# Graph attention over 8192 nodes on one Trainium2 core: context loaded by 64 rows per partition, the first strips and x issued from two queues

**Profiler page.** How to read it: one execution, slowest core, us unless ns; L and a number is a source line. 1 busy time by engine, 2 the same in 40 slices (tenths; PEclk the granted TensorE clock), 3 DMA queues, 4 the chain that set the end, 5 groups by cost and what they waited for, 6 DMA issues and landing times.

```text
span 1550.0 us, 28426 instructions
## 1 busy us (share of the span) xinstructions
PE 1380.2 (89%) x12334; PEld 1206.2 (78%) x12334; DVE 1309.7 (85%) x1181; ACT 650.4 (42%) x722; POOL 84.7 (5%) x212
## 2 busy tenths in 40 slices
PE   1000599999999999999999999999999999999998
PEld 0000588888888888888888888888888888888887
DVE  3644998989899899989898989999899998899881
ACT  0038444444444444444444444354444444444440
POOL 0004100000000000000000000000000000000000
PEclk6555899999999999999999999999999999999999
DMA  9998599898989898898989899888989898998860
GB/s 222 222 216 193 153 228 225 208 241 202 234 217 232 215 231 221 220 223 209 243 203 235 214 226 228 218 226 211 233 207 237 209 237 210 228 226 208 211 175 12
DMA packets 94033, 329.60 MB, mean 213 GB/s; under 512 B 20048, under 2 KB 44624, under 8 KB 61136
## 3 DMA queue, kind: packets, MB, share of 16 engines
q1 hardware_dynamic: 93904, 327.76, 86.0%
HBM read 319.29 MB, written 8.39 MB: 211 GB/s over the span
## 4 chain that ended last, share of the span: by engine, by line
PE 87%; SPq 7%; DVE 3%; ACT 2%; DMA 1%; issue 0%; POOL 0%; POOLq 0%; ACTq 0%; DVEq 0%
PE ps L342 29%; PE ps L339 29%; PE ps L340 29%; SPq L221 4%; SPq L239 3%; DVE X L586 1%; DMA T<-in_x_dram 1%; DVE strip L625 1%; ACT X L374 1%; DVE T L669 1%; ACT ps L367 0%; ACT strip L403 0%; SPq L233 0%; SPq L216 0%; PE pt L310 0%
## 5 line engine op out<-in xcount | busy, mean ns | idle before, releaser
L339 PE MATMUL ps<-X,T 128*128 128x257 f16 x4096 | 1115.1, 273 | 40.2 <-DVE T L669 40.2
L340 PE MATMUL ps<-X,T 128*128 128x257 f16 x4096 | 1112.5, 272 | 0.0
L342 PE MATMUL ps<-X,T 128*128 128x257 f16 x4032 | 1106.7, 274 | 0.0
L403 ACT ACTIVATE strip<-strip 128x2048 f32<-128x2048 f32 x256 | 488.9, 1911 | 494.3 <-DMA strip<-in_adj_dram 494.3
L669 DVE STREAM_TRANSPOSE T<-strip 128x2048 f32<-128x2048 f32 x256 | 589.2, 2302 | 74.5 <-PE ps L342 74.4
L625 DVE SCALAR_TENSOR_TENSOR strip<-tab,arow,strip 128x2048 f32<-128x2048 f32 x256 | 597.7, 2335 | 51.3 <-ACT strip L403 50.6
L339 PEld LDWEIGHTS ps<-X,T 128*128 128x128 f16 x4096 | 404.8, 99 | 91.5 <-issue 25.4
L340 PEld LDWEIGHTS ps<-X,T 128*128 128x128 f16 x4096 | 399.1, 97 | 61.2
L342 PEld LDWEIGHTS ps<-X,T 128*128 128x128 f16 x4032 | 390.9, 97 | 55.1
L384 ACT ACTIVATE xs<-ps,small 128x256 f32<-128x256 f32 x64 | 30.3, 474 | 157.7 <-DVE small L674 157.5
L291 POOL TENSOR_SCALAR small<-small 128x1 f32<-128x1 f32 x64 | 12.3, 192 | 1316.6 <-ACT xs L392 1316.6
(11 more groups left out here) (95 smaller groups left out, 284.8 us busy)
## 6 DMA issues: line engine op xcount, KB each, us to landing
strip<-in_adj_dram SPq DMA_DIRECT2D x1024, 256.0 KB, 4.7
xs<-in_L_gnn_context_dram SPq DMA_DIRECT2D x15, 1024.0 KB, 9.9
T<-in_L_gnn_context_dram SPq DMA_DIRECT2D x16, 512.0 KB, 19.2
X<-in_L_gnn_context_dram SPq DMA_DIRECT2D x16, 512.0 KB, 20.2
xs<-in_x_dram SPq DMA_DIRECT2D x64, 128.0 KB, 5.1
out_dram<-xs SPq DMA_DIRECT2D x64, 128.0 KB, 5.0
xs<-in_x_dram SPq DMA_DIRECT2D x8, 512.0 KB, 15.2
T<-in_x_dram SPq DMA_DIRECT2D x8, 512.0 KB, 14.8
```

The source lines that it names most:

```text
L339: nc.tensor.matmul(ps[o][:, 0:D + 1], hi, X16[:, jb, 0:D + 1], start=(jb == 0), stop=False)
L340: nc.tensor.matmul(ps[o][:, 0:D + 1], lo, X16[:, jb, 0:D + 1], start=False, stop=False)
L342: m = nc.tensor.matmul(ps[o][:, 0:D + 1], hi, X16[:, jb, D + 2:2 * D + 3], start=False, stop=(jb == JB - 1))
L403: nc.scalar.activation(s, s, ACT.Relu, scale=KEEP).then_inc(s_m, 1)
```

**Old kernel.**

| what | value |
|---|---|
| median of 3 runs | 1550.3 us (1550.2 to 1551.43) |
| the profiled execution | 1551.78 us |
| its span, first to last instruction | 1550.0 us |
| PE busy (matmul) | 1380.2 us, 89% |
| DVE busy | 1309.7 us, 85% |
| ACT busy | 650.4 us, 42% |
| granted TensorE clock, mean | 0.947 |
| HBM read | 319.29 MB, 211 GB/s over the span |

**Computes.**

```
in_fts = context @ W_common.T                      # context 8192x512, W_common 256x512
left  = in_fts @ w_left + b_left                   # one number per node
right = in_fts @ w_right + b_right
logits = left[:, None] + right[None, :]            # 8192x8192
logits = where(logits >= 0, logits, 0.2 * logits)
logits = where(adj <= 0, -inf, logits)
out = layernorm(x + relu(softmax(logits) @ x))     # x 8192x256, all fp32
```

**Modification.** It has these parts.

- Context: partition p gets the 64 consecutive rows from 64p, a chunk is 8 of them (16 KB on each partition), and one DMA over 128 partitions loads it, in place of four of 32. So r[p, j] belongs to another node: node 64p + j. The table's transpose writes with another stride. F, which scales x, needs the old layout, so one small DVE transpose makes rT from r.
- Strips 0 to 3 are issued ahead of x. Quadrants 0 and 1 of these strips and of x are issued by SP, quadrants 2 and 3 by ACT, from ACT's own queue, at the head of its program. ACT's strips wait for context chunk 5.
- x comes in five chunks (16, 16, 16, 8, 8 rows); the sums of squares take four rows at a time, into gw, and stand behind the four first keep.
- DVE does masked and transposed of strips 0 to 3 ahead of the scale (x_factors); masked of strips 4 to 7 now stand among the low parts, nine rows at a time, and transposed 4 to 6 follow one another.
- POOL makes the low parts of 28 rows, not 24, DVE of 36, and rows are taken in an order that mixes both.

```
-    NX = 4
+    XCH = [(0, 16), (16, 32), (32, 48), (48, 56), (56, 64)]
+    NX = len(XCH)
+    SW = 4
...
-    NPL = 24
-    XC = JB // NX
+    NPL = 28
+    NHI = 2
...
-        SS = sb("SS", [P, HB])
+        SS = sb("SS", [P, JB // SW])
+        rT = sb("rT", [P, JB])
...
+        order = []
+        for i in range(NPL // 4):
+            order += list(range(4 * i, 4 * i + 4))
+            order += list(range(NPL + i * (JB - NPL) * 4 // NPL, NPL + (i + 1) * (JB - NPL) * 4 // NPL))
+        when = {j: i for i, j in enumerate(order)}
...
+        def strip_quarter(queue, n, q):
+            queue.dma_start(strip[q * B:(q + 1) * B, n % NB, :],
+                            adj[n * B:(n + 1) * B, q * NQ:(q + 1) * NQ]).then_inc(s_adj[n % NB], 16)
+        def x_quarter(queue, c, q):
+            j0, j1 = XCH[c]
+            queue.dma_start(xrows(j0, j1 - j0)[q * B:(q + 1) * B, :, :],
+                            x[q * NQ + j0 * B:q * NQ + j1 * B, :].rearrange("(j p) d -> p j d", p=B)).then_inc(s_x[c], 16)
...
         @block.sync
         def _(sp):
             def load_strip(n):
-                b = n % NB
                 for q in (0, 2, 1, 3):
-                    sp.dma_start(strip[q * B:(q + 1) * B, b, :],
-                                 adj[n * B:(n + 1) * B, q * NQ:(q + 1) * NQ]).then_inc(s_adj[b], 16)
+                    strip_quarter(sp, n, q)
             def store(g):
                 sp.wait_ge(s_out, g + 1)
                 sp.dma_start(lctx0 if b == 0 else lctx, rows).then_inc(s_lc, 16)
             def load_context(c):
-                for q in (0, 2, 1, 3):
-                    rows = ctx_in[q * NQ + c * CT * B:q * NQ + (c + 1) * CT * B, :]
-                    sp.dma_start(cstage[c][q * B:(q + 1) * B, :, :],
-                                 rows.rearrange("(t p) k -> p t k", p=B)).then_inc(s_ctx[c], 16)
+                sp.dma_start(cstage[c], ctx_in.rearrange("(p j) k -> p j k", p=P)[:, c * CT:(c + 1) * CT, :]).then_inc(
+                    s_ctx[c], 16)
             sp.dma_start(W, w_common.rearrange("(p h) k -> p h k", p=P)).then_inc(s_w, 16)
             for c, v in enumerate((w_right, w_left)):
                 load_context(c)
             for c, v in enumerate((b_right, b_left)):
                 sp.dma_start(bias[:, c:c + 1], v.broadcast_to([P, 1])).then_inc(s_b, 16)
-            for c in range(NX):
-                if c == NX // 2:
-                    sp.wait_ge(s_dot, 2 * CT)
-                for q in (0, 2, 1, 3):
-                    r0 = q * NQ + c * XC * B
-                    sp.dma_start(xrows(c * XC, XC)[q * B:(q + 1) * B, :, :],
-                                 x[r0:r0 + XC * B, :].rearrange("(j p) d -> p j d", p=B)).then_inc(s_x[c], 16)
             sp.wait_ge(s_v, 2)
             for n in range(NB):
-                load_strip(n)
+                for q in (0, 1):
+                    strip_quarter(sp, n, q)
+            sp.wait_ge(s_dot, 2 * CT)
+            for c in range(NX):
+                for q in (0, 1):
+                    x_quarter(sp, c, q)
...
             for j in range(0, NPL, XB):
                 rows = xrows(j, XB)
-                pool.wait_ge(s_xh, j + XB)
+                pool.wait_ge(s_xh, when[j + XB - 1] + 1)
...
-            order0 = list(range(NPL, JB)) + list(range(NPL))
             for g in range(NG):
                 o = g % 2
                 pe.wait_ge(s_t, (g + 1) * SG)
                 if g >= 2:
                     pe.wait_ge(s_y, g - 1)
-                if g == 0:
-                    pe.wait_ge(s_ss, HB)
-                for jb in range(JB):
+                for i, jb in enumerate(order if g == 0 else range(JB)):
                     hi, lo = T16[:, o, jb, :, 1], T16[:, o, jb, :, 0]
                     if g == 0:
-                        pe.wait_ge(s_xh, jb + 1)
-                    nc.tensor.matmul(ps[o][:, 0:D + 1], hi, X16[:, jb, 0:D + 1], start=(jb == 0), stop=False)
+                        pe.wait_ge(s_xh, i + 1)
+                    nc.tensor.matmul(ps[o][:, 0:D + 1], hi, X16[:, jb, 0:D + 1], start=(i == 0), stop=False)
                     nc.tensor.matmul(ps[o][:, 0:D + 1], lo, X16[:, jb, 0:D + 1], start=False, stop=False)
                     if g > 0:
                         m = nc.tensor.matmul(ps[o][:, 0:D + 1], hi, X16[:, jb, D + 2:2 * D + 3], start=False,
-                                             stop=(jb == JB - 1))
+                                             stop=(i == JB - 1))
                 if g == 0:
-                    for i, jb in enumerate(order0):
+                    for i, jb in enumerate(order):
                         if jb < NPL:
                             pe.wait_ge(s_xp, jb + 1)
                         else:
...
+            act.wait_ge(s_ctx[NCH - 3], 16)
+            act.wait_ge(s_v, 2)
+            for n in range(NB):
+                for q in (2, 3):
+                    strip_quarter(nc.scalar, n, q)
+            act.wait_ge(s_dot, 2 * CT)
+            for c in range(NX):
+                for q in (2, 3):
+                    x_quarter(nc.scalar, c, q)
...
-            for j in range(HB):
-                if 2 * j % XC == 0:
-                    act.wait_ge(s_x[2 * j // XC], 64)
-                if j >= 1:
-                    act.wait_ge(s_ss, j)
-                nc.scalar.activation(ps[1][:, 0:2 * D], xrows(2 * j, 2).rearrange("p j d -> p (j d)"), ACT.Square,
-                                     accum_out=SS[:, j:j + 1]).then_inc(s_ss, 1)
...
+            def square_sums(c):
+                act.wait_ge(s_x[c], 64)
+                for j in range(XCH[c][0], XCH[c][1], SW):
+                    if j >= SW:
+                        act.wait_ge(s_ss, j // SW)
+                    nc.scalar.activation(gw[:, 0:SW * D], xrows(j, SW).rearrange("p j d -> p (j d)"), ACT.Square,
+                                         accum_out=SS[:, j // SW:j // SW + 1]).then_inc(s_ss, 1)
...
             with act.If(general == 0):
                 for n in range(NB):
                     keep(n)
-                    for j in range(n * 10, n * 10 + 10):
-                        high_part(j)
-                for j in range(NB * 10, JB):
+                for c in range(NX):
+                    square_sums(c)
+                for j in order[0:JB // 2]:
                     high_part(j)
                 for n in range(NB, NS):
                     g, k = divmod(n, SG)
...
                     keep(n)
+                    if n < 2 * NB:
+                        for j in order[JB // 2 + (n - NB) * 8:JB // 2 + (n - NB + 1) * 8]:
+                            high_part(j)
...
-                dve.wait_ge(s_ctx[c], 64)
+                dve.wait_ge(s_ctx[c], 16)
...
+            nc.vector.transpose(rT[:, :].rearrange("p (c h) -> p h c", h=NHI),
+                                r[:, :].rearrange("p (h c) -> p h c", h=NHI)).then_inc(s_lr, 1)
...
-            nc.vector.tensor_scalar(F[:, :], r[:, :], rmax, fast, ALU.subtract, ALU.mult).then_inc(s_arg, 1)
+            dve.wait_ge(s_lr, 2)
+            nc.vector.tensor_scalar(F[:, :], rT[:, :], rmax, fast, ALU.subtract, ALU.mult).then_inc(s_arg, 1)
...
-            nc.vector.transpose(tab[:, :].rearrange("p (j c) -> p j c", c=B),
+            nc.vector.transpose(tab[:, :].rearrange("p (c j) -> p j c", c=B),
                                 word[:, 0:JB].rearrange("p (j c) -> p j c", c=1).broadcast_to([P, JB, B])).then_inc(s_tab, 1)
...
-            dve.wait_ge(s_ss, HB)
-            nc.vector.tensor_reduce(ssx, SS[:, :], AX.X, ALU.max).then_inc(s_sc, 1)
...
-            nc.vector.tensor_scalar(Fx[:, :], F[:, :], sc, None, ALU.mult).then_inc(s_Fx, 1)
...
-            def low_parts():
-                dve.wait_ge(s_Fx, 1)
-                for j in range(NPL, JB):
-                    dve.wait_ge(s_xh, j + 1)
-                    nc.vector.scalar_tensor_tensor(out=X16[:, j, D + 2:2 * D + 2], in0=xrows(j), scalar=Fx[:, j:j + 1],
-                                                   in1=X16[:, j, 0:D], op0=ALU.mult,
-                                                   op1=ALU.subtract).then_inc(s_xl, 1)
-                dve.wait_ge(s_xl, JB - NPL)
+            def x_factors():
+                dve.wait_ge(s_ss, JB // SW)
+                nc.vector.tensor_reduce(ssx, SS[:, :], AX.X, ALU.max).then_inc(s_sc, 1)
...
+                nc.vector.tensor_scalar(Fx[:, :], F[:, :], sc, None, ALU.mult).then_inc(s_Fx, 1)
+            def low_part(j):
+                dve.wait_ge(s_xh, when[j] + 1)
+                nc.vector.scalar_tensor_tensor(out=X16[:, j, D + 2:2 * D + 2], in0=xrows(j), scalar=Fx[:, j:j + 1],
+                                               in1=X16[:, j, 0:D], op0=ALU.mult, op1=ALU.subtract).then_inc(s_xl, 1)
...
-                    if n + 1 < NS and n != SG - 1:
+                    if n + 1 < NS and not SG - 1 <= n < 2 * SG - 1:
                         masked(n + 1)
+                    if n == SG:
+                        x_factors()
+                        dve.wait_ge(s_Fx, 1)
```

(47 more changed lines are left out.)

6 lines of the change are left out of this document (removed).

**Outcome.** The edit saved 1.2% of the run time.

The changed kernel takes 1532.37 us (median of 4 runs, 1531.82 to 1532.65) against 1550.25 for the kernel before: a ratio of 0.9884, 95% interval 0.9867 to 0.9901. That is 17.9 us faster where 31.4 were forecast; the direction and the range hold, the time is 13.5 us over the forecast. The profiled execution took 1531.82 us, its span 1530.0.

A forecast was written before the change was run, and what follows sets the result against it. TensorE bounds the kernel from group 1 on, DMA loads before it. Fx at 102.6 plus 62 us starts group 1 at 164.6; with 1354.0 the span is 1518.6, the forecast median 1518.9 us, range 1500 to 1536.

The forecast's parts named there:

- Two parts, and only the start moves: Whole span: 1354.0 us from group 1 on, TensorE's own, stays; only group 1's start moves, 31.4 us earlier.
- Context at 380 GB/s: Context load: wide DMAs pass at 380 GB/s, lower end 222; dots end at 65 us.
- The slower rival: Context load: the 128 KiB stride gains no rate, all passes at 222 GB/s; 1563 us, chance 0.04.
- the doubt about the PSUM write: Table's transpose: the wider PSUM stride costs between 2.3 us and twice that; 2.3 taken.
- x at 300 GB/s: Load of x and strips: 300 GB/s for 8.4 MB, 222 for SP's last 2.1 MB; x in at 97.5 us.
- The rival that the halves serialise: Load of x: both queues share one queue's rate, 240 GB/s; x in at 105, time 1526 us, chance 0.20.
- ACT's issues block its exponentials: Before the table: ACT's 18 DMA issues may delay its exponentials; 10 us late would cost 2; no chance given.
- The cover of 8 us: Strips ahead of x: DVE free at 92, wanted at 99.9, so a table up to 8 us later costs nothing.
- Fx to group 1 at 62: From the factors Fx to group 1's first product: 62 us, against 62.3 before; bounds 51 and 67.
- The lock: Low parts after Fx: POOL's and DVE's instructions exclude each other, 42.7 us in a row, the last done 44.5 after Fx.
- the forecast's lower bound: Fx to group 1 with DVE and POOL not excluding each other: 51 us, with strip 8 issued at 38.
- The sum: Whole kernel: group 1 starts at 164.6 us, span 1518.6, profiled execution 1520.4, median 1.5 below it, 1518.9.

The follow-up runs named there:

- ctx_only: The kernel before with only the wide context DMAs and the reordering of r they need; 1517.57 us, ratio 0.9791.
- x_by_sp: The changed kernel, but SP issues all four quadrants of x and ACT keeps its strip halves; 1534.94 us, ratio 0.9901.
- act_late: The changed kernel with ACT's x issues spread: chunks 0 and 1 ahead of the exponentials, the others ahead of keeps 0, 2 and 3; 1524.46 us.
- x_first: ctx_only's order, x ahead of SP's strips, with x in five chunks, sums of four rows and quadrants 2 and 3 issued by ACT; 1521.77 us.
- strips_wait: x_first with one more wait: SP issues strips only after ACT's exponentials; 1523.92 us, ratio 0.9844 to the kernel before.
- pool_low_out: The changed kernel without POOL's scaling and low parts, their share of the product left out (filled with zero); 1521.7 us, ratio 0.9813.

**Why the prediction was partly right.**

**Two parts, and only the start moves:** right. 1354.1 us behind group 1's first product.

**Context at 380 GB/s:** right, undersized: 423 to 435 (442 in ctx_only). The dots ended at 64.4, forecast 65, but by two errors that cancel: ACT's strip halves beside the last chunks dragged the rate to 210 (50 to 60 us), where 380 was taken; without them the dots end at 59.0 (ctx_only). The slower rival (no gain from the wide DMA) is dead: a pitch of 128 KiB with 16 KB pieces shows no loss, 423 GB/s and more. So is the doubt about the PSUM write, 2.33 us as before.

**x at 300 GB/s:** right as a mean. x was whole at 96.5, forecast 97.5: 10.3 MB in the 36.5 us from 60 on, 283 GB/s, where the forecast's two terms (300 and 222) make 280. It is made up otherwise: 249 to 252 while SP's queue still had strips, 322 to 347 once it had x too, and a thin tail of 5 us. The rival that the halves serialise falls: 220 in one queue (x_by_sp) against 347 in two (the change, act_late, x_first), in the same order of chunks. The Trainium skill (page "SBUF — State Buffer", section "Can I just issue two DMAs to hit both halves?"), which that rival names, finds 6% where these runs find 50 to 60%; the measurement decides.

**ACT's issues block its exponentials:** this is the step that failed. The prediction saw the mechanism, but took "some nine" DMAs as in flight, counted on the context's DMAs of 0.5 MB with 2 KB pieces, so that 2.8 MB of ACT's 6.3 had to land first, "at 55 to 65 us", and costed a delay of 10 us at 2. In truth 4.92 MB of ACT's had landed when it came free: only 1.37 MB were in flight (1.37 again in act_late, 1.16 in x_first, 1.62 in strips_wait). What sets that amount no run separates. ACT's share of the rate was small besides: 58 GB/s from 60 to 70 us, packet for packet beside SP's larger ones, which the strips ahead of x brought. That took to 83.8. The exponential was 16.7 us late, and the table, ready at 88.9, was over the 85 us that the forecast had named as a sign of being wrong.

**The cover of 8 us** was counted for DVE's strips only. On that path alone, DVE done at 107.8 and 2.5 us of chain, Fx would have come at 110.3, 7.7 us over the forecast. ACT's own path was longer: four keeps and 16 sums, 26.3 us, of which the sums were to run under x's arrival ("ACT keeps up meanwhile"), now began at 85.4, and 85.4 + 26.3 + 2.5 gives 114.2. Fx was forecast at 102.6: 11.6 us. By the forecast's own 5.1 us behind x it would have been ready at 101.6. Cover on one engine does not help another that is delayed too. act_late, which moves ACT's issues alone, gives back 7.9 of the 13.5 us. What is left there is again ACT's row of sums, by its trace; no run of the change takes that away too. ctx_only's 15 us are no measure of it, since 6.1 of them are x's arrival.

**Fx to group 1 at 62:** the number is right, 61.7, in part by luck. The lock is there: the last low part is done 44.0 us after Fx, forecast 44.5, and without POOL the stage takes 51.0, the forecast's lower bound. But SP did not issue strip 8 at 46. It waited for the buffer, until DVE had masked strip 7 and transposed strip 4, and issued at 162.73, 48.5 us after Fx. The kernel before shows that wait already: transposed of strip 4 from 180.26 for 2.30 us, strip 8 issued at 182.59. The 2.8 us for "the 1 MB in front" made up for it, and that term came out at nothing: issue to keep took 6.6 us. The lower bound had the wait right (38, measured 37.9 in pool_low_out). That POOL's part comes first at its turns was only a bound; all four first low parts wait (1824 to 2357 ns). What is not split further is how the remaining 51 us divide between ACT's high parts and strip 8.

**The sum:** the span is 11.4 us over its forecast (1530.0 against 1518.6): 11.6 at Fx, the rest within 0.4. The other 2.1 us of the 13.5 are no part of the kernel's steps: the median was put 1.5 us below the profiled execution, as before, and lies 0.55 above it.

**What to carry to other kernels.**

Before a compute engine is given DMAs to issue, count what must land before its last issue goes out, and what stands behind it on that engine: all of it starts that late, whatever the other engines have as cover. Look at the size of the pieces in the other queues as well: beside larger ones, small pieces get the smaller share. When a change has three parts, price each alone; here the widest DMA alone (0.979) beat all three together (0.988), and the finer sums on top of it gave the best (0.977). A faster first product of one group is worth nothing if the next group waits for the same load.
